# Attention scores that run on by differences of key blocks, and a last 128-column piece summed by a second product with ones

## The chip, the cores and the metric

The kernel runs on one core of a Trainium2 chip, as a single launch. The metric is device microseconds of that core, lower is better. Its engines are called PE (TensorE matrix products; PEld is its weight load), DVE (VectorE), ACT (ScalarE), POOL (GpSimd) and SP (SyncE, which issues the DMAs). Each works through its own list of instructions in order, and semaphores make one wait for another.

## The reference

An input x of 2 x 1024 x 128 goes through a branch (a gated linear recurrence whose states make queries and keys of an attention over all positions) and beside it through four decoder layers. The branch is not touched by the change. What each decoder layer computes:

```python
h = _rms(x, ln1_w[l])
q, k, v = h @ wq, h @ wk, h @ wv            # 16 query heads, 4 key heads, 64 wide
q = q * cos + _rot_half(q) * sin            # k likewise
scores = einsum('bhqd,bhkd->bhqk', q, k) / sqrt(64) + causal_bias
h = (softmax(scores) @ v) @ wo
x = clip(x + h, -100, 100)
h = _rms(x, ln2_w[l])
probs = softmax(h @ wr); topv, topi = top_k(probs, 2)       # 8 experts
for e in range(8):
    out = out + comb[..., e] * ((silu(h @ wg[e]) * (h @ wu[e])) @ wd[e])
x = clip(x + out, -100, 100)
```

Everything is float32.

## The kernel before, in words

A layer is one program block: 160 attention steps, then 32 half visits of the experts.

**Steps.** `PAIRS` lists 32 pairs of heads for each layer: batch, half of the 512 + 512 = 1024 queries (`qc`), key heads, and so on. A pair of the first half has three steps, one of the second half seven; each step takes one block of 128 keys against up to 512 queries. The diagonal blocks see fewer queries (512, 384, 256), and the last step of a pair, the "double" step, takes the last two key blocks together, in 256 columns each. `score(s)` (L1199) forms the scores with keys on the partitions, 512 columns for each of the two heads. Queries and keys are split into a high and a low part (`q_hi`, `q_lo`, `k_hi`, `k_lo`), so a block is three products, and a fourth (L1229, `shift`) subtracts the row maximum. All go into one pair of PSUM banks, so `score(s)` waits for the exponentials of step s-1 (L1128, ACT), which read it. POOL masks the diagonal blocks (L1038); DVE adds the first head's probabilities into `prob_sum` (L917) and POOL the second's (L1050); PE multiplies them with the values (`mix`, L1249), two steps later. After the pair, products with ones sum `prob_sum` over the keys (`denominators`, L801), ACT forms the reciprocal, and POOL scales (L1057).

**Units.** Between score and mix of a step PE does units: projections of keys, queries and values of coming pairs (L745, L752), and the coarse scores (L765), whose maxima DVE takes (L563, L565), a transpose (L806) turns, and `shift_rows` (L473, SP) carries into `shift`. `schedule()` (L195) gives each step its units by credits, which come from the columns of each step (`spans`). All engines walk through the steps with fixed lags.

**Keys and queries** go the same way ("rope"): ACT copies the projection (`raw`, L646), SP swaps its rows by four DMAs (L461), DVE multiplies with the cosines (L515), POOL with the sines and adds (`sines`, L522, L525), ACT casts the high part (`high`, L538), DVE subtracts the low part (`low`, L545). Three slots (`ROPES`) hold what is under way.

**Experts.** SP loads gate, up and down weights of visit v into slot v % 4 (`WRING`; `load_expert`, L447). POOL splits gate and up (`split(v)`, L1068, L1070). For each half visit i PE multiplies gate (waits for the split), up, and down (L1304), ACT does the silu (L1153), DVE the product (`gated`, L960). In half visits 18 to 30 the next layer's first key and three queries (32, 33, 34) are prepared beside them: ACT takes their raw copies at i = 19, 19, 21 and 22, POOL their sines behind split(12), split(13) and split(14), and ACT's high casts of the key and query 32 stand behind silu(21), ahead of silu(22).

## Time and profile before

| | |
|---|---|
| three runs | 3463.18, 3463.84, 3467.03 us; median 3463.84 |
| profiled execution | 3460.29 us, its span 3458.6 us |
| busy in the span | PE 3008.2 us (87%), DVE 2326.5 (67%), POOL 1675.4 (48%), ACT 1646.2 (48%) |
| the four attentions | about 550 to 1095, 1280 to 1822, 2007 to 2549, 2734 to 3279 us |
| the four expert parts | about 1095 to 1280, 1822 to 2007, 2549 to 2734, 3279 to 3447 us |

The four layers are alike in the trace to about 1%, so one of them, the second (1280 to 2007 us), is read for all. Busy is time in which an instruction runs on the engine; a row of the form "[0.62 <-POOL prob_sum L1050]" gives the idle time just before it and whose result ended it.

### The profile page before, as it was taken

What the parts mean: (1) busy time and instruction counts of PE and PEld (TensorE: products, weight loads), DVE (VectorE), ACT (ScalarE), POOL (GpSimd) and SP (SyncE); (2) the same over time, 40 slices, a digit from 0 to 9 for tenths busy, and PEclk for the clock granted to TensorE, in tenths of its full rate; (3) what the DMA queues carried; (4) which work ended last, traced back from release to release, by engine and by line L of the source; (5) the groups of instructions that cost most, each with busy time, mean ns of one, the idle gap of its engine ahead of it and who ended that gap; (6) DMA issues with size and microseconds to landing.
All of it is one profiled execution on the core that took longest, in us unless ns stands there. A gap on an engine that the chain in (4) does not pass through costs nothing. (4 is left out here: it accounts for less than half of the span.)

```text
span 3458.6 us, 52182 instructions
## 1 busy us (share of the span) xinstructions
PE 3008.2 (87%) x17704; PEld 1627.1 (47%) x17704; DVE 2326.5 (67%) x4702; ACT 1646.2 (48%) x2175; POOL 1675.4 (48%) x1746
## 2 busy tenths in 40 slices
PE   5777866988989998999988989899889898989898
PEld 2223223444445864444447744444458544444477
DVE  6436335886886558877875667868856688777654
ACT  4774863444545335455543344455443344454431
POOL 0000005677755228677662256776642376776521
PEclk9998987999999999999999999999999999999999
DMA  2000012001000111001000120010001200100011
GB/s 57 2 11 1 3 26 55 17 20 25 17 12 19 41 54 26 15 22 30 7 16 28 41 53 16 20 28 14 10 19 46 56 17 17 32 20 10 4 33 48
DMA packets 87078, 85.36 MB, mean 25 GB/s; under 512 B 17824, under 2 KB 64032, under 8 KB 86816
## 3 DMA queue, kind: packets, MB, share of 16 engines
q1 hardware_dynamic: 86816, 82.02, 9.2%
q8 instruction: 145, 2.38, 0.3%
q14 instruction: 117, 0.96, 0.1%
HBM read 36.35 MB, written 2.10 MB: 11 GB/s over the span
## 5 line engine op out<-in xcount | busy, mean ns | idle before, releaser
L1128 ACT ACTIVATE probs<-banks 128x1024 f32<-128x1024 f32 (+1 forms) x512 | 496.2, 969 | 508.6 <-PE banks L1229 494.1
L1050 POOL TENSOR_TENSOR prob_sum<-prob_sum,probs 128x512 f32<-128x512 f32 (+3 forms) x640 | 679.2, 1061 | 27.6 <-POOL prob_sum L1050 17.3
L917 DVE TENSOR_TENSOR prob_sum<-prob_sum,probs 128x512 f32<-128x512 f32 (+3 forms) x640 | 577.5, 903 | 132.0 <-POOL probs L1038 59.9
L1249 PE MATMUL banks<-probs,values 128*64 128x512 f32 (+3 forms) x2560 | 508.1, 493 | 0.0
L563 DVE TENSOR_REDUCE earlier<-banks 128x1 f32<-128x512 f32 x512 | 328.0, 681 | 131.0 <-PE banks L765 130.4
L1057 POOL TENSOR_TENSOR mixed<-mixed,recip 128x512 f32<-128x512 f32 x128 | 169.9, 1327 | 446.3 <-ACT recip L661 446.3
L765 PE MATMUL banks<-k_hi,q_hi 64*128 64x512 f32 (+3 forms) x1536 | 321.8, 415 | 64.2 <-DVE maxima L565 17.8
L565 DVE CUSTOM_DVE_ANT_0 unused<-banks,causal 128x128 f32<-128x128 f32 (+3 forms) x512 | 229.4, 484 | 168.0 <-PE banks L765 159.3
L522 POOL TENSOR_TENSOR swapped<-swapped,sin 128x512 f32<-128x512 f32 x160 | 222.2, 1389 | 209.3 <-DMA swapped<-raw 209.2
L1219 PE MATMUL banks<-q_hi,k_hi 64*128 64x512 f32 (+2 forms) x1536 | 289.8, 400 | 38.8 <-PEq L436 15.2
L960 DVE TENSOR_TENSOR probs<-banks,mixed 128x1024 f32<-128x1024 f32 x128 | 156.7, 1224 | 243.0 <-ACT mixed L1153 114.8
L1038 POOL TENSOR_SCALAR_AFFINE_SELECT probs<-probs 128x256 f32<-128x256 f32 x448 | 246.0, 562 | 149.5 <-ACT probs L1128 144.4
L765 PEld LDWEIGHTS banks<-k_hi,q_hi 64*128 64x128 f32 x1536 | 151.0, 190 | 354.4 <-issue 205.0
L1153 ACT ACTIVATE mixed<-banks 128x1024 f32<-128x1024 f32 x128 | 131.5, 1027 | 373.5 <-PE banks L1269 373.2
L565 DVE CUSTOM_DVE_ANT_0 unused<-banks,causal,earlier 128x128 f32<-128x128 f32 (+3 forms) x512 | 260.6, 545 | 58.4 <-PE banks L765 42.8
L1249 PEld LDWEIGHTS banks<-probs,values 128*64 128x64 f32 x2560 | 151.3, 138 | 226.3 <-issue 171.4
L1219 PEld LDWEIGHTS banks<-q_hi,k_hi 64*128 64x128 f32 x1536 | 141.4, 189 | 236.9 <-issue 146.9
L1219 PE MATMUL banks<-q_hi,k_lo 64*128 64x512 f32 (+2 forms) x1536 | 252.7, 350 | 0.0
L1304 PEld LDWEIGHTS banks<-wd,probs 128*128 128x128 f32 x2048 | 245.4, 191 | 14.0 <-issue 6.1
L1219 PE MATMUL banks<-q_lo,k_hi 64*128 64x512 f32 (+2 forms) x1536 | 251.9, 350 | 0.0
L1229 PE MATMUL banks<-shift,shift_one 64*128 64x512 f32 (+1 forms) x1280 | 251.0, 385 | 0.0
L1304 PE MATMUL banks<-wd,probs 128*128 128x128 f32 x2048 | 250.6, 276 | 0.0
(184 smaller groups left out, 5053.9 us busy)
## 6 DMA issues: line engine op xcount, KB each, us to landing
swapped<-raw SPq DMA_DIRECT2D x640, 64.0 KB, 2.0
wgu<-in_wg_dram SPq DMA_DIRECT2D x64, 128.0 KB, 2.1
wgu<-in_wu_dram SPq DMA_DIRECT2D x64, 128.0 KB, 2.3
wd<-in_wd_dram SPq DMA_DIRECT2D x64, 128.0 KB, 2.3
shift<-maxrow SPq DMA_DIRECT2D x256, 2.0 KB
wq<-in_wq_pairs_dram SPq DMA_DIRECT2D x4, 512.0 KB, 3.6
wo<-in_wo_pairs_dram SPq DMA_DIRECT2D x4, 512.0 KB, 3.6
mixed<-in_x_dram SPq DMA_DIRECT2D x2, 512.0 KB, 5.0
```

The source lines that it names most:

```text
L522: pool.tensor_tensor(to, to, m.sin[:, rope_positions(plan.ropes[r])], ALU.mult).then_inc(m.s_sin, 1)
L563: dve.reduce_max(m.earlier[:, i, qb:qb + 1], bank[:, 0:HALF], AX.X).then_inc(m.s_max, 1)
L565: dve.tensor_tensor_reduce(out=m.unused[i][:, 0:keys], in0=bank[:, 0:keys], in1=m.causal[:, HALF - keys:HALF], scale=1.0, scalar=m.earlier ...
L765: mm = pe.matmul(m.bank[plan.banks[n][i]][:, 0:keys], m.q_hi[q_slot(h)][rows, qb * P:(qb + 1) * P], m.k_hi[k_slot(kh)][rows, gp, 0:keys], ...
L917: dve.tensor_tensor(to, to, m.probs[s % PROBS][:, 0, column:column + HALF - q0], ALU.add).then_inc(m.s_add_v, 1)
L1038: pool.affine_select(out=part, in_=part, compare_op=ALU.is_ge, fill=0.0, base=0, pattern=[[0, 2], [1, P]], channel_multiplier=-1).then_inc ...
L1050: pool.tensor_tensor(to, to, m.probs[s % PROBS][:, 1, column:column + HALF - q0], ALU.add).then_inc(m.s_add_p, 1)
L1128: act.activation(to[:, :, q0:HALF], scores[:, :].rearrange("p (k q) -> p k q", k=2)[:, :, q0:HALF], ACT.Exp, scale=1.0 / math.sqrt(HD)).th ...
L1219: pe.matmul(scores[:, i * HALF + column:i * HALF + column + HALF - q0], stationary[rows, gp, t % 4 * P:(t % 4 + 1) * P], moving[rows, q0:H ...
L1229: mm = pe.matmul(to, m.shift_one[rows, :], shift, start=False, stop=True, skip_group_check=True)
L1249: mm = pe.matmul(heads[i * HD:(i + 1) * HD, q0:HALF], m.values[k_slot(kh)][:, (kt + x) % 4, g * HD:(g + 1) * HD], probs[:, i, column:colum ...
L1304: mm = pe.matmul(m.down_bank[:, tt * C:(tt + 1) * C], m.act_in[i % 2][:, tt * P:(tt + 1) * P], m.wd[:, n % WRING, f, :], start=(f == 0 and ...
```

## The change

Scores of a pair run on in PSUM: the shift is put in once, at the first step (`seed`), and each later step adds the products of the queries with the difference between this key block and the one before (`d_hi`, `d_lo`). So the shift product of the later steps is gone. The double step adds 256 columns of differences and puts the last block apart, in 128 columns (a seed and three products with `k_hi` and `last_lo`); its exponentials are 768 wide, where they were 1024. The last block's probabilities are no longer added on DVE and POOL: the denominators get a second product with ones, of 128 columns.

For each key, POOL forms the differences behind its rope (subtractions of 384 and 128 columns, or copies of 128), ACT casts their high part (`high_step`), and DVE takes two low parts, of 128 and 512 columns. The maxima instruction L565 writes the output that nobody reads back into its PSUM bank, where it wrote to a tile in SBUF. Expert weights have two slots where they had four, the down weights are loaded apart (`load_down`), and the transfers of the next layer stand at other places of SP's list.

```diff
-WRING = 4
+WRING = 2
...
+def first_column(s):
+    return min(column for _, _, column in products(s))
...
-        return [(0, q0, 0), (1, q0 + P, q0 + P)]
+        return [(0, q0, q0), (1, q0 + P, q0 - P)]
...
-    spans = [HALF - first_query(s) * (not is_double(s)) for s, _ in slots]
+    spans = [HALF - first_column(s) for s, _ in slots]
...
+def load_down(sp, m, d, layer, v):
+    i, e = v % WRING, VISITS[v][1]
+    sp.dma_start(m.wd[:, i, :, :], d["wd"][layer, e].rearrange("(j p) c -> p j c", p=P)).then_inc(m.s_down_load[i], 16)
...
-        sp.wait_ge(m.s_rotated, r - ROPES + 1)
+        before = plan.ropes[r - ROPES]
+        sp.wait_ge(m.s_low if before[0] == "key" else m.s_rotated, r - ROPES + 1)
...
-    pool.tensor_tensor(m.rotated[r % ROPES][:, :], m.rotated[r % ROPES][:, :], to, ALU.add).then_inc(m.s_rotated, 1)
+    rotated = m.rotated[r % ROPES]
+    pool.tensor_tensor(rotated[:, :], rotated[:, :], to, ALU.add).then_inc(m.s_rotated, 1)
+    if plan.ropes[r][0] == "key":
+        kh, gp = plan.ropes[r][1:3]
+        k = plan.key_number(r)
+        pool.wait_ge(m.s_rotated, r + 1)
+        if kh % 2 == 0:
+            if k:
+                pool.wait_ge(m.s_diff, 2 * k)
+            pool.tensor_copy(m.carry[:, gp, :], rotated[:, HALF - P:HALF]).then_inc(m.s_carry, 1)
+        pool.tensor_tensor(m.swapped[r % ROPES][:, P:HALF], rotated[:, P:HALF], rotated[:, 0:HALF - P], ALU.subtract).then_inc(m.s_diff, 1)
+        if kh % 2:
+            if plan.keys_carried(r):
+                pool.wait_ge(m.s_carry, plan.keys_carried(r))
+            pool.tensor_tensor(m.swapped[r % ROPES][:, 0:P], rotated[:, 0:P], m.carry[:, gp, :], ALU.subtract).then_inc(m.s_diff, 1)
+        else:
+            pool.tensor_copy(m.swapped[r % ROPES][:, 0:P], rotated[:, 0:P]).then_inc(m.s_diff, 1)
...
+def high_step(act, m, plan, r):
+    if plan.ropes[r][0] == "key":
+        k = plan.key_number(r)
+        act.wait_ge(m.s_diff, 2 * (k + 1))
+        act.copy(differences_of(m, plan.ropes[r])[0], m.swapped[r % ROPES][:, :]).then_inc(m.s_diff_high, 1)
 def low(dve, m, plan, r):
     hi, lo = rope_target(m, plan.ropes[r])
     dve.wait_ge(m.s_high, r + 1)
-    dve.tensor_tensor(lo, m.rotated[r % ROPES][:, :], hi.bitcast(F32), ALU.subtract).then_inc(m.s_low, 1)
+    if plan.ropes[r][0] == "query":
+        dve.tensor_tensor(lo, m.rotated[r % ROPES][:, :], hi.bitcast(F32), ALU.subtract).then_inc(m.s_low, 1)
+    else:
+        k = plan.key_number(r)
+        step_hi, step_lo, last_lo = differences_of(m, plan.ropes[r])
+        if plan.ropes[r][1] % 2 == 0:
+            dve.wait_ge(m.s_carry, plan.keys_carried(r))
+        dve.tensor_tensor(last_lo, m.rotated[r % ROPES][:, HALF - P:HALF], hi[:, HALF - P:HALF].bitcast(F32), ALU.subtract).then_inc(m.s_last_low, 1)
+        dve.wait_ge(m.s_diff_high, k + 1)
+        dve.tensor_tensor(step_lo, m.swapped[r % ROPES][:, :], step_hi.bitcast(F32), ALU.subtract).then_inc(m.s_low, 1)
...
-                dve.tensor_tensor_reduce(out=m.unused[i][:, 0:keys], in0=bank[:, 0:keys], in1=m.causal[:, HALF - keys:HALF],
+                dve.tensor_tensor_reduce(out=bank[:, 0:keys], in0=bank[:, 0:keys], in1=m.causal[:, HALF - keys:HALF],
...
-            mm = pe.matmul(to[i * HD:(i + 1) * HD, :], m.ones[:, :], m.prob_sum[h % 3][:, i, :], start=True, stop=True)
+            pe.matmul(to[i * HD:(i + 1) * HD, :], m.ones[:, :], m.prob_sum[h % 3][:, i, :], start=True, stop=False)
+        _, q0, column = products(last_step(h))[1]
+        for i in range(2):
+            mm = pe.matmul(to[i * HD:(i + 1) * HD, q0:HALF], m.ones[:, :], m.probs[last_step(h) % PROBS][:, i, column:column + HALF - q0],
+                           start=False, stop=True)
...
-                    transfers(sp, m, plan, {13: next_units()[0:5], 14: next_units()[5:7], 15: next_units()[7:14]}.get(v, ()))
-                sp.wait_ge(m.s_down_unit, FCH * (v - WRING + 1))
+                    transfers(sp, m, plan, {11: next_units()[0:5], 12: next_units()[5:7], 13: next_units()[7:8]}.get(v, ()))
+                sp.wait_ge(m.s_w_lo, v - WRING + 1)
                 load_expert(sp, m, d, layer, v)
+                if v > WRING:
+                    sp.wait_ge(m.s_down_unit, FCH * (v - WRING))
+                    load_down(sp, m, d, layer, v - 1)
+            sp.wait_ge(m.s_down_unit, FCH * (len(VISITS) - WRING))
+            load_down(sp, m, d, layer, len(VISITS) - 1)
             if not last:
-                transfers(sp, m, plan, next_units()[14:])
+                transfers(sp, m, plan, next_units()[8:])
...
-                for x, q0, column in products(s):
-                    if kt > 1:
-                        dve.wait_ge(m.s_add_v, adds_until(s - 1) + x)
-                    to = m.prob_sum[h % 3][:, 0, q0:]
-                    dve.tensor_tensor(to, to, m.probs[s % PROBS][:, 0, column:column + HALF - q0], ALU.add).then_inc(m.s_add_v, 1)
+                _, q0, column = products(s)[0]
+                if kt > 1:
+                    dve.wait_ge(m.s_add_v, adds_until(s - 1))
+                to = m.prob_sum[h % 3][:, 0, q0:]
+                dve.tensor_tensor(to, to, m.probs[s % PROBS][:, 0, column:column + HALF - q0], ALU.add).then_inc(m.s_add_v, 1)
...
-                q0 = 0 if is_double(s) else first_query(s)
+                q0 = first_column(s)
...
                 for n in units_at(s):
                     scalar_unit(act, m, plan, n)
+                for r in ropes_at(s - HIGH_LAG):
+                    high_step(act, m, plan, r)
...
                 if i == 22:
+                    high_step(act, m, plan, ropes)
                     scalar_unit(act, m, plan, place["query", LAYER_PAIRS + 2])
...
-                terms = ((m.k_hi[kh], m.q_hi[slot]), (m.k_hi[kh], m.q_lo[slot]), (m.k_lo[kh], m.q_hi[slot]))
-                blocks = [(kt, HALF // 2, 0), (kt + 1, HALF // 2, HALF // 2)] if is_double(s) else [(kt, first_query(s), first_query(s))]
-                for x, (stationary, moving) in enumerate(terms):
-                    for t, q0, column in blocks:
-                        for i in range(2):
-                            rows = slice(HD * i, HD * (i + 1))
-                            pe.matmul(scores[:, i * HALF + column:i * HALF + column + HALF - q0], stationary[rows, gp, t % 4 * P:(t % 4 + 1) * P],
-                                      moving[rows, q0:HALF], start=(x == 0 and t == kt), stop=False, skip_group_check=True)
-                for i in range(2):
-                    rows = slice(HD * i, HD * (i + 1))
-                    if is_double(s):
-                        shift = m.shift[h % SHIFTS][rows, HALF // 2:HALF].unsqueeze(1).broadcast_to([HD, 2, HALF // 2])
-                        to = scores[:, i * HALF:(i + 1) * HALF].rearrange("p (k q) -> p k q", k=2)
-                    else:
-                        shift = m.shift[h % SHIFTS][rows, blocks[0][1]:HALF]
-                        to = scores[:, i * HALF + blocks[0][1]:(i + 1) * HALF]
-                    mm = pe.matmul(to, m.shift_one[rows, :], shift, start=False, stop=True, skip_group_check=True)
+                kh, t = k_slot(kh), kt % 4
+                q_hi, q_lo, rows_of = m.q_hi[slot], m.q_lo[slot], [slice(HD * i, HD * (i + 1)) for i in range(2)]
+                def seed(q0, column):
+                    for i, rows in enumerate(rows_of):
+                        pe.matmul(scores[:, i * HALF + column:i * HALF + column + HALF - q0], m.shift_one[rows, :], m.shift[h % SHIFTS][rows, q0:HALF],
+                                  start=True, stop=False, skip_group_check=True)
+                def add_products(terms, q0, column):
+                    for stationary, moving in terms:
+                        for i, rows in enumerate(rows_of):
+                            mm = pe.matmul(scores[:, i * HALF + column:i * HALF + column + HALF - q0], stationary[rows, :], moving[rows, q0:HALF],
+                                           start=False, stop=True, skip_group_check=True)
+                    return mm
+                keys = slice(t * P, (t + 1) * P)
+                step_hi, step_lo = m.d_hi[kh][:, gp, keys], m.d_lo[kh][:, gp, keys]
+                if kt == 0:
+                    seed(0, 0)
+                mm = add_products(((step_hi, q_hi), (step_hi, q_lo), (step_lo, q_hi)), first_query(s), first_query(s))
+                if is_double(s):
+                    q0, column = products(s)[1][1:3]
+                    k_hi, k_lo = m.k_hi[kh][:, gp, HALF - P:HALF], m.last_lo[kh][:, gp, :]
+                    seed(q0, column)
+                    mm = add_products(((k_hi, q_hi), (k_hi, q_lo), (k_lo, q_hi)), q0, column)
                 mm.then_inc(m.s_scores, 1)
```

In the order in which instructions stand on PE, the last two steps of a second-half pair in the first layer are, before (names of the kernel; "x2" are the two heads):

```order
L765 MATMUL banks<-k_hi,q_hi 128x512 x2
L1219 MATMUL banks<-q_hi,k_hi 128x384 x2
L1219 MATMUL banks<-q_lo,k_hi 128x384 x2
L1219 MATMUL banks<-q_hi,k_lo 128x384 x2
L1229 MATMUL banks<-shift,shift_one 128x384 x2
L765 MATMUL banks<-k_hi,q_hi 128x256 x2
L1249 MATMUL banks<-probs,values 64x512 x2
L1219 MATMUL banks<-q_hi,k_hi 128x256 x4
L1219 MATMUL banks<-q_lo,k_hi 128x256 x4
L1219 MATMUL banks<-q_hi,k_lo 128x256 x4
L1229 MATMUL banks<-shift,shift_one 128x512 x2
```

and now:

```order
L1310 MATMUL banks<-q_hi,d_hi 128x384 x2
L1310 MATMUL banks<-q_lo,d_hi 128x384 x2
L1310 MATMUL banks<-q_hi,d_lo 128x384 x2
L826 MATMUL banks<-k_hi,q_hi 128x512 x2
L1344 MATMUL banks<-probs,values 64x512 x2
L1310 MATMUL banks<-q_hi,d_hi 128x256 x2
L1310 MATMUL banks<-q_lo,d_hi 128x256 x2
L1310 MATMUL banks<-q_hi,d_lo 128x256 x2
L1303 MATMUL banks<-shift,shift_one 128x128 x2
L1310 MATMUL banks<-q_hi,k_hi 128x128 x2
L1310 MATMUL banks<-q_lo,k_hi 128x128 x2
L1310 MATMUL banks<-q_hi,last_lo 128x128 x2
```

The shift product has left the 384-column step, and the double step has changed from four passes over 512 columns for each head to three over 256 and four over 128.

On SP, where the experts of one layer end (the last loads, `wgu` and `wd`, and the transfers of the next layer's key and queries, `swapped`), before:

```order
L451 DMA wd<-in_wd_dram 128x2x128
L461 DMA swapped<-raw 32x512 x8
L449 DMA wgu<-in_wg_dram 128x256
L450 DMA wgu<-in_wu_dram 128x256
L451 DMA wd<-in_wd_dram 128x2x128
L461 DMA swapped<-raw 32x512 x4
L449 DMA wgu<-in_wg_dram 128x256
L450 DMA wgu<-in_wu_dram 128x256
L451 DMA wd<-in_wd_dram 128x2x128
L461 DMA swapped<-raw 32x512 x4
```

and now, the loads being those of visits 11, 12, 13, 14 and 15:

```order
L489 DMA swapped<-raw 32x512 x8
L472 DMA wgu<-in_wg_dram 128x256
L473 DMA wgu<-in_wu_dram 128x256
L478 DMA wd<-in_wd_dram 128x2x128
L489 DMA swapped<-raw 32x512 x4
L472 DMA wgu<-in_wg_dram 128x256
L473 DMA wgu<-in_wu_dram 128x256
L478 DMA wd<-in_wd_dram 128x2x128
L489 DMA swapped<-raw 32x512 x4
L472 DMA wgu<-in_wg_dram 128x256
L473 DMA wgu<-in_wu_dram 128x256
L478 DMA wd<-in_wd_dram 128x2x128
```

The transfers stood ahead of the loads of visits 13, 14 and 15; now those of the key and query 32 stand ahead of load 11, that of query 33 ahead of load 12, and that of query 34 ahead of load 13.

On POOL at the same place, with what each row waits for, before (split(12) is the first two rows, then the key's sines, query 32's, split(13), query 33's):

```order
L1068 CAST q_hi<-wgu 128x512 [waits up,expert0]
L1070 TENSOR_TENSOR q_lo<-wgu,q_hi 128x512 [waits w_hi]
L522 TENSOR_TENSOR swapped<-swapped,sin 128x512 [waits swap0]
L525 TENSOR_TENSOR rotated<-rotated,swapped 128x512 [waits cos,sin]
L522 TENSOR_TENSOR swapped<-swapped,sin 128x512 [waits swap1]
L525 TENSOR_TENSOR rotated<-rotated,swapped 128x512 [waits cos,sin]
L1068 CAST q_hi<-wgu 128x512 [waits up,expert1]
```

and now:

```order
L1146 CAST q_hi<-wgu 128x512 [waits up,expert0]
L1148 TENSOR_TENSOR q_lo<-wgu,q_hi 128x512 [waits w_hi]
L550 TENSOR_TENSOR swapped<-swapped,sin 128x512 [waits swap0]
L554 TENSOR_TENSOR rotated<-rotated,swapped 128x512 [waits cos,sin]
L562 COPY carry<-rotated 128x128 [waits diff,rotated]
L563 TENSOR_TENSOR swapped<-rotated 128x384
L569 COPY swapped<-rotated 128x128
L550 TENSOR_TENSOR swapped<-swapped,sin 128x512 [waits swap1]
L554 TENSOR_TENSOR rotated<-rotated,swapped 128x512 [waits cos,sin]
L1146 CAST q_hi<-wgu 128x512 [waits up,expert1]
```

The three rows of the differences have come between the key's sines and query 32's; split(12) still stands ahead of all of them.

## Rows read from the trace of the kernel before

**Rows 1.** Windows of one attention and one expert part: length; PE, PEld, DVE, ACT, POOL busy; clock.
```profile
1280.00:1822.00 542.00, 491.54 (x2945) 233.59 (x2945) 412.76 (x857) 266.40 (x375) 371.92 (x388) 0.97 0.10 24
1822.00:2007.00 185.00, 169.86 (x999) 140.97 (x997) 109.82 (x251) 61.45 (x73) 45.29 (x45) 0.98 0.12 32
```

**Rows 2.** Waits of PE in the second layer's attention: us, times, longest.
```profile
PE banks L806 <- DVE maxima L565: 20.6, 11, 7.0
PE banks L801 <- POOL prob_sum L1050: 5.2, 6, 1.9
```

**Rows 3.** PE timeline, a full step and denominators: start, duration, instruction, idle before.
```profile
1545.68 0.40 PE L1219 MATMUL banks<-q_hi,k_lo 64*128 64x512 f32 x2
1545.91 0.39 PE L1229 MATMUL banks<-shift,shift_one 64*128 64x512 f32 x2
1546.92 1.08 PE L801 MATMUL banks<-prob_sum,ones 128*64 128x512 f32 x4 [0.62 <-POOL prob_sum L1050]
1547.81 0.63 PE L1249 MATMUL banks<-probs,values 128*64 128x512 f32 x2
```

**Rows 4.** PE timeline, a double step.
```profile
710.08 0.50 PE L1219 MATMUL banks<-q_hi,k_hi 64*128 64x256 f32 x4
...
710.88 0.39 PE L1229 MATMUL banks<-shift,shift_one 64*128 64x512 f32 x2
711.14 0.50 PE L765 MATMUL banks<-k_hi,q_hi 64*128 64x512 f32 x2
```

**Rows 5.** Groups by line and shape, whole run: busy us, mean ns, idle before.
```profile
L917 DVE TENSOR_TENSOR prob_sum<-prob_sum,probs 128x128 f32<-128x128 f32 x128 | 101.6, 794 | 4.4
L1050 POOL TENSOR_TENSOR prob_sum<-prob_sum,probs 128x384 f32<-128x384 f32 x128 | 147.5, 1152 | 8.1 <-POOL prob_sum L1050 7.8 <-PE banks L1249 0.3
L1050 POOL TENSOR_TENSOR prob_sum<-prob_sum,probs 128x128 f32<-128x128 f32 x128 | 68.0, 531 | 10.0
L538 ACT CAST k_hi<-rotated 128x512 fp32r<-128x512 f32 x32 | 19.9, 620 | 51.6 <-POOL rotated L525 51.6
L1249 PE MATMUL banks<-probs,values 128*64 128x128 f32 x512 | 50.5, 276 | 0.0
L563 DVE TENSOR_REDUCE earlier<-banks 128x1 f32<-128x512 f32 x512 | 328.0, 681 | 131.0 <-PE banks L765 130.4
L565 DVE CUSTOM_DVE_ANT_0 unused<-banks,causal,earlier 128x512 f32<-128x512 f32 x128 | 90.8, 746 | 25.3 <-PE banks L765 22.4
```

**Rows 6.** ACT timeline at the turn to the third layer: silu(22).
```profile
1948.66 1.03 ACT L1153 ACTIVATE mixed<-banks 128x1024 f32<-128x1024 f32 x1 [2.87 <-PE banks L1269]
```

**Rows 7.** SP's DMA issues at the same turn.
```profile
1944.29 2.41 SPq L461 DMA_DIRECT2D swapped<-raw  x4
1952.60 0.33 SPq L449 DMA_DIRECT2D wgu<-in_wg_dram  x1
1952.97 0.43 SPq L450 DMA_DIRECT2D wgu<-in_wu_dram  x1
1953.46 0.43 SPq L451 DMA_DIRECT2D wd<-in_wd_dram  x1
```

**Rows 8.** POOL timeline, a split and the sines of a query behind it.
```profile
1956.05 0.61 POOL L1068 CAST k_hi<-wgu 128x512 fp32r<-128x512 f32 x1 [5.25 <-DMA wd<-in_wd_dram]
1956.74 1.27 POOL L1070 TENSOR_TENSOR k_lo<-wgu,k_hi 128x512 fp32r<-128x512 f32 x1
1958.15 1.56 POOL L522 TENSOR_TENSOR swapped<-swapped,sin 128x512 f32<-128x512 f32 x1
1959.79 1.28 POOL L525 TENSOR_TENSOR rotated<-rotated,swapped 128x512 f32<-128x512 f32 x1
```

**Rows 9.** Four microseconds behind a stop of PE: PE's busy time and its clock, 0.50.
```profile
1756.00:1760.00 4.00, 3.04 (x6) 0.88 (x7) 2.10 (x6) 0.27 (x1) 0.00 (x0) 0.50 0.00 1
```

**Rows 10.** PE timeline in that stretch.
```profile
1757.26 1.98 PE L1249 MATMUL banks<-probs,values 128*64 128x512 f32 x4
...
1762.60 1.08 PE L1249 MATMUL banks<-probs,values 128*64 128x512 f32 x4
```

More of the change, by code:

```diff
@@ L115, in adds_until @@
 def adds_until(s):
-    return sum(len(products(k)) for k in range(s + 1) if STEPS[k][1] > 0)
+    return sum(STEPS[k][1] > 0 for k in range(s + 1))
 def last_step(h):
@@ L272, in rope_count, with key_number, keys_carried, rope_of_key @@
         return self.ropes.index(unit) + 1 if unit in self.ropes else 0
+    def key_number(self, r):
+        return sum(unit[0] == "key" for unit in self.ropes[:r])
+    def keys_carried(self, r):
+        return sum(unit[0] == "key" and unit[1] % 2 == 0 for unit in self.ropes[:r + 1])
+    def rope_of_key(self, k):
+        return [r for r, unit in enumerate(self.ropes) if unit[0] == "key"][k]
     def shifts_until(self, h):
@@ L1203, in score @@
                 if kt == 0:
[L1205 to L1207 removed]
+                    ropes = [plan.rope_count(("query", h)), *(plan.rope_count(("key", 2 * b + x, gp)) for x in range(qc + 1))]
+                    if max(ropes):
+                        pe.wait_ge(m.s_low, max(ropes))
+                    if max(ropes[1:]):
+                        pe.wait_ge(m.s_last_low, plan.key_number(max(ropes[1:])))
                     if plan.shifts_until(h):
@@ L1931, in semaphores @@
     m.s_scratch = [m.sem(f"scratch{i}") for i in range(2)]
+    m.s_down_load = [m.sem(f"down_load{i}") for i in range(WRING)]
     m.s_expert = [m.sem(f"expert{i}") for i in range(WRING)]
```

51 lines of the change are left out of this document (33 added, 18 removed).

## The prediction

> **What bounds the kernel now.** I read the windows of one layer first. In its attention PE is busy 491.5 of 542 us, 0.907 of the time, at a clock of 0.97; DVE follows with 412.8, POOL with 371.9, ACT with 266.4 [rows 1]. In the expert part PE is busy 169.9 of 185 us [rows 1]. So PE sets the pace in both, and what is taken from it should come back nearly whole, as long as no other engine takes its place. The waits of PE come second: of what little it waits in an attention, the most is for the row maxima (20.6 us in 11 waits, one of 7.0), then for POOL's sums (5.2) [rows 2]. The second bound therefore lies with DVE and POOL, at places, not throughout. The timelines, third, give the price of single steps; those of ACT, SP and POOL at the turn of a layer show which result each waits for there.
>
> **PE.** One pair of 512-column products follows the other after 1545.91 - 1545.68 = 0.23 us [rows 3]; by its columns one of 384 takes 0.17. The double step runs from 710.08 to 711.14, 1.06 us for four passes [rows 4]. A second-half pair loses the shift product of four full steps (4 x 0.23 = 0.92) and of the 384-column step (0.17). Its double step goes from 4 x 512 to 3 x 256 + 4 x 128 = 1280 columns a head: by columns 0.34 less; I take 0.25, since there are more short products and the first of a group costs more than the rest (1.06 - 3 x 0.24 = 0.34). Against this stands the second product with ones: 128 columns of plain float32 took 0.276 in the mix, and a quarter of the denominators, (1547.81 - 1546.92) / 4, is 0.22 [rows 3, 5]; I take 0.27. A second-half pair thus gains 0.92 + 0.17 + 0.25 - 0.27 = 1.07 us, a first-half pair, which has one 384-column step and one double step, 0.17 + 0.25 - 0.27 = 0.15. Sixteen of each make 19.5 us a layer; at PE's share of 0.907, 17.7 of it reaches the end.
>
> **DVE and POOL.** The adds of 128 columns go: 794 ns on DVE and 531 on POOL, one per pair [rows 5]. In second-half pairs, where PE is bound, I count nothing. In the short first-half pairs the sums follow each other closely; there between nothing and 0.79 x 16 = 12.7 us can come back, and I take 0.4 a pair, 6 us. The exponentials of a double step shrink by a quarter; ACT, half idle, hides it.
>
> **Keys.** Eight keys a layer (32 of them in [rows 5]; seven within an attention) get work added. POOL has a subtraction of 384 columns and 128 more: by the sums of the same shapes 1.15 + 0.53 = 1.68 us [rows 5]. ACT has a second cast, 0.62, which stands in its list with the exponentials and waits for POOL; DVE one of 128 columns more, 0.79 by the same group. If all hides, the price is nothing; if all three follow one another in the way of a score, 3.1. ACT already waits 51.6 / 32 = 1.6 us for POOL at each key's cast [rows 5], so POOL is late at just these places, and the new cast waits behind more of POOL's work. I take 1.6, about the middle: 7 x 1.6 = 11.2 us a layer. The sums that are queued behind the differences on POOL are what PE already waits for [rows 2].
>
> Attention: -17.7 - 6 + 11.2 = -12.5 a layer, -50 for four. The credits move units among steps too (the coarse products most of all); no row prices this, and I leave it at nothing, with some 10 us either way in the range.
>
> **The maxima's output.** L565 writes into PSUM where it wrote to SBUF, 1024 times. No row shows DVE writing to PSUM. The nearest: with its second input and its write the instruction takes 746 ns at 512 columns, a reduction that reads the same bank and writes nothing of that size 681 [rows 5]. The write can cost or give back no more than about that difference, 65 ns, which is 67 us of DVE over the run, half of it perhaps in PE's way; I take 0, as the pass over the columns is what its time goes into. The Trainium skill speaks against me here: "Perfetto Trace Analysis", section Optimizing Scalar/DVE Operations, gives DVE an overhead of some 60 ns for an access to SBUF and 125 for PSUM. No run here shows it yet; by that rule, an estimate, 1024 x 65 ns = 67 us of DVE would be added, and with half of it on the path the sum would be 33 us higher.
>
> **The turn of a layer, three times.** Here I expect a new stop. Before, load 12 was done long ahead, and split(12) and the sines behind it were early enough. Now load 12 stands on SP behind the transfer of query 33, POOL's split(12) waits for load 12, the sines of the key and of query 32 stand behind split(12), and ACT's casts of both stand ahead of silu(22). PE cannot go on without silu(22). I add up what rows give: the transfer's issue starts at 1944.29 and takes 2.41, to 1946.70; the two loads' issue 0.33 + 0.43, to 1947.46 [rows 7]. From the end of the last issue (1953.46 + 0.43) to POOL's first instruction with the weights (1956.05) it is 2.16 [rows 7, 8]: 1949.62. The split takes until the sines begin 1958.15 - 1956.05 = 2.10: 1951.72; sines and add 1959.79 + 1.28 - 1958.15 = 2.92: 1954.64 [rows 8]; the differences 1.68: 1956.32; query 32's sines 2.92: 1959.24; its cast 0.62 [rows 5]: 1959.86. Before, silu(22) began at 1948.66 [rows 6]: 11.2 us later. Query 34's transfer now waits for the key's low parts, and load 13, split(13), query 33's sines and its cast ahead of silu(24) stand behind it; that gives about 1 us more. Lastly, PE that has stopped for so long comes back slow: after its wait for the maxima the clock was 0.50, half of the upper level, and 3.04 us of its 4 were busy; the same mix took 1.98 there and 1.08 later [rows 9, 10]. Half of 3.04 is 1.5. Together 13.7 us, in three turns 41. If some of the cover is still there the price falls to nothing; if the second stop is as long as the first, it is 22 a turn.
>
> The rest of the expert part I cost at nothing: two slots are enough as long as POOL splits a visit ahead, and the down weights come later than before but two visits ahead of their use. The first key, in the block ahead of the layers, costs its 1.68 and little more once: 2.
>
> **Sum.** -50 + 41 + 2 = -7 on the profiled 3460.29: 3453. The median of the runs lies 3.55 above the profiled execution, so 3457 by that; the PE term I have rounded down at each step (the 0.34 of the double step by its columns), which is worth up to 0.09 x 32 x 4 = 11 us, and I give it 2. Forecast 3455, 3435 to 3475 on its own. A measurement of this kernel can tell some 0.2%, 7 us, from no change.
>
> **Rivals.**
> Slower, by the keys: each key holds the exponentials for the whole 3.1 us, since POOL's chain and ACT's cast are in one line with them and the next score waits for the exponentials. Then 1.5 x 28 = 42 is added: 3497. For it speaks ACT's existing wait of 1.6 at a key; against it that a POOL sum can wait for two steps without a mix waiting. The kernel is slower than before from a price of 1.6 + 9 / 28 = 1.9 a key.
> The write into PSUM costs the 65 ns, half of it on the path: 3455 + 33 = 3488. For it the waits for the maxima; against it that the instruction's time grows with its columns.
> The PE time doesn't reach the end, so the change doesn't do what it says: scores wait for exponentials, sums and maxima, and only half of 19.5 comes back: 0.41 x 19.5 x 4 = 32 more: 3487. Against it PE's share of 0.907.
> No stop at the turn: SP is far enough ahead, or the casts are not waited for; then 41 come off: 3414. Against it the order of the lists, in which each piece stands behind the other.
>
> **Chances.** Forecast 0.42, keys 0.15, PSUM write 0.08, hidden PE time 0.10, no stop 0.20, anything else 0.05. Of the forecast's own 0.42, 0.23 lie below 3457, 0.11 within 7 us of 3464, 0.08 above; the three slow cases give 0.03 of theirs to no change. With the no-stop case and 0.02 of the rest, faster is 0.45, the same 0.15, slower 0.40. The range that leaves out no more than 2 in 10 goes from 3408 to 3500.
>
> **What would show it.** The windows of an attention should be 10 to 15 us shorter, with about 20 us less of PE busy and a wait of ACT for POOL's differences at each key. At the turn silu(22) should stand behind some 10 us of idle ACT and PE, released by POOL's rotated, with the clock at 0.50 behind it. The mean of the maxima instruction should stay at 746 ns for 512 columns. I am wrong if the expert parts are as long as before, if PE's waits in the attention grow by what its busy time falls, or if the maxima instruction's mean moves by tens of ns.

## The result, and the profile after

The changed kernel takes 3485.83 us (median of 5 runs, 3478.76 to 3491.83); the kernel before takes 3464.11 beside it. The ratio is 1.0056, 95% interval 1.0039 to 1.0073: it is slower, by some 20 us. The forecast was 3455, faster than before, so the sign was wrong. The time lies outside the forecast's own 3435 to 3475, and inside the wide range of 3408 to 3500 that takes in the rivals. The profiled execution took 3487.18 us.

The head of the page after (span; busy time by engine):

```profile
span 3485.3 us, 51827 instructions
PE 2966.7 (85%) x17448; PEld 1609.6 (46%) x17448; DVE 2263.5 (65%) x4606; ACT 1640.1 (47%) x2207; POOL 1663.1 (48%) x1698
```

PE is busy 41.5 us less and the kernel lasts 26.7 us longer. To see where, the run is cut at ACT's silus, which mark the same places in both programs. Times in us; an attention runs from silu(31) of one layer to silu(0) of the next (the first from 550 us), a turn from silu(21) to silu(31):

| | attention 1 | 2 | 3 | 4 | turn 1 | 2 | 3 |
|---|---|---|---|---|---|---|---|
| before | 549.6 | 555.6 | 555.6 | 558.9 | 55.3 | 55.1 | 55.6 |
| after | 542.0 | 547.8 | 551.6 | 551.5 | 72.9 | 73.1 | 72.8 |

The attentions gained 26.8 where 50 was forecast; the three turns lost 52.8 where 41 was. All else agrees within 1 us.

**The turn.** ACT's timeline, second layer (answers to [rows 6]; start, duration, instruction, idle before):

```profile
1945.34 1.03 ACT L1235 ACTIVATE mixed<-banks 128x1024 f32<-128x1024 f32 x1 [4.78 <-PE banks L1364]
...
1957.91 0.62 ACT L582 CAST k_hi<-rotated 128x512 fp32r<-128x512 f32 x1 [10.59 <-POOL rotated L554]
1962.01 0.62 ACT L582 CAST q_hi<-rotated 128x512 fp32r<-128x512 f32 x1 [3.48 <-POOL rotated L554]
1962.53 1.02 ACT L1235 ACTIVATE mixed<-banks 128x1024 f32<-128x1024 f32 x1
...
1970.31 1.02 ACT L1235 ACTIVATE mixed<-banks 128x1024 f32<-128x1024 f32 x1 [5.77 <-PE banks L1364]
1975.68 0.62 ACT L582 CAST q_hi<-rotated 128x512 fp32r<-128x512 f32 x1 [4.34 <-POOL rotated L554]
1976.20 1.01 ACT L1235 ACTIVATE mixed<-banks 128x1024 f32<-128x1024 f32 x1
1986.42 1.03 ACT L1235 ACTIVATE mixed<-banks 128x1024 f32<-128x1024 f32 x1 [9.20 <-PE banks L1364]
```

SP's issues there (answers to [rows 7]):

```profile
1946.86 3.48 SPq L489 DMA_DIRECT2D swapped<-raw  x4
1950.39 0.58 SPq L472 DMA_DIRECT2D wgu<-in_wg_dram  x1
1951.01 0.46 SPq L473 DMA_DIRECT2D wgu<-in_wu_dram  x1
```

POOL's timeline, split(12) and the last of the sines behind it (answers to [rows 8]):

```profile
1953.37 0.61 POOL L1146 CAST q_hi<-wgu 128x512 fp32r<-128x512 f32 x1 [9.71 <-DMA wgu<-in_wu_dram]
...
1960.72 1.26 POOL L554 TENSOR_TENSOR rotated<-rotated,swapped 128x512 f32<-128x512 f32 x1
```

And two windows, in the stop and behind it (answers to [rows 9], columns as in [rows 1]):

```profile
1953.00:1963.00 10.00, 0.00 (x0) 0.00 (x0) 0.00 (x0) 1.61 (x3) 8.31 (x9) 0.61 0.03 8
1964.00:1969.00 5.00, 4.36 (x20) 4.23 (x21) 3.46 (x10) 0.54 (x2) 0.00 (x0) 0.52 0.22 51
```

The stop stands as it was worked out: transfer, load, split behind the load, sines behind the split, casts, silu(22). Silu(21) to silu(22) was 5.9 and is 17.2: 11.3 more, where the sum gave 11.2. That the sizes agree so closely is luck: the transfer and the two loads took 4.6 us to issue (1946.86 to 1951.47), 1.4 more than the rows of before gave, and the load's way to POOL and POOL's steps behind it were shorter by nearly as much. PE does nothing for those 10 us and has a clock of 0.52 behind them. What was too small is the rest: silu(24) waits for query 33's cast in the same way, and silu(25) comes 10.2 behind silu(24), where it was 5.7. DVE has the low part of query 33 and two maxima behind that cast, and PE stops another 3.3 us for these maxima:

```profile
1976.33 1.76 DVE L598 TENSOR_TENSOR q_lo<-rotated,q_hi 128x512 fp32r<-128x512 f32 x1 [2.84 <-ACT q_hi L582]
1979.24 0.79 PE L826 MATMUL banks<-k_hi,q_hi 64*128 64x512 f32 x2 [3.32 <-DVE maxima L626]
```

**The attention.** PE's waits in the second layer (answers to [rows 2]):

```profile
PE banks L873 <- DVE maxima L626: 17.4, 10, 6.2
PE banks L1344 <- ACT mixed L1189: 11.7, 4, 4.6
PE banks L863 <- POOL prob_sum L1128: 8.1, 4, 4.5
```

The wait for `mixed` is new (0.2 us in the second layer before): the first mix of a pair waits until ACT has copied the heads of the pair before. One such place, over ACT, POOL and PE:

```profile
1307.92 0.62 ACT L582 CAST k_hi<-rotated 128x512 fp32r<-128x512 f32 x1 [1.96 <-POOL rotated L554]
...
1308.20 1.44 POOL L563 TENSOR_TENSOR swapped<-rotated 128x384 f32<-128x384 f32 x1
...
1309.96 0.62 ACT L590 CAST d_hi<-swapped 128x512 fp32r<-128x512 f32 x1 [0.94 <-POOL swapped L569]
1310.49 0.58 ACT L1189 COPY mixed<-banks 128x512 f32<-128x512 f32 x1
...
1311.21 1.98 PE L1344 MATMUL banks<-prob_sum,values 128*64 128x512 f32 x4 [3.69 <-ACT mixed L1189]
```

ACT stands behind POOL's differences with the copy of the heads queued after its second cast, and PE's mix, when it runs, takes 1.98, the half-clock time of [rows 10]. Of PE's 3.69 us here only ACT's 0.94 for the differences and the 0.5 of its second cast are new work on the key; the 1.96 ahead of them are for the key's sines.

The double step is shorter by 0.21 us, where 0.25 was taken (answers to [rows 4]): 572.78 - 571.93 = 0.85 where it was 1.06.

```profile
571.93 0.38 PE L1310 MATMUL banks<-q_hi,d_hi 64*128 64x256 f32 x2
...
572.78 0.27 PE L826 MATMUL banks<-k_hi,q_hi 64*128 64x128 f32 x2
```

And the windows of three attentions (answers to [rows 1]):

```profile
1281.00:1828.90 547.90, 486.12 (x2938) 233.54 (x2938) 403.38 (x848) 267.41 (x386) 373.61 (x380) 0.95 0.09 23
2018.40:2570.00 551.60, 489.50 (x2937) 234.04 (x2937) 401.10 (x848) 267.58 (x386) 372.60 (x380) 0.94 0.09 23
2758.90:3310.40 551.50, 488.63 (x2937) 234.74 (x2938) 403.38 (x848) 267.35 (x386) 373.15 (x380) 0.94 0.09 21
```

PE's clock was 0.97 and is 0.94 to 0.95, so busy time no longer compares. I therefore split each attention in windows of 2 us: PE's work at full speed is busy time x clock, what the clock costs is busy time x (1 - clock), and the rest is idle. Summed over the four attentions of a profiled execution, in us, with the experiments below:

| | length | work at full speed | cost of the clock | idle |
|---|---|---|---|---|
| before | 2219.7 | 1935.8 | 62.2 | 221.7 |
| after | 2192.9 | 1850.7 | 93.8 | 248.3 |
| e1 turn | 2191.0 | 1850.6 | 93.1 | 247.3 |
| e3 in place | 2230.6 | 1932.9 | 68.3 | 229.4 |
| e5 no POOL part | 2155.3 | 1850.6 | 78.1 | 226.6 |
| e6 keyless | 2155.2 | 1849.7 | 95.1 | 210.4 |
| e9 keyless, old order | 2166.6 | 1856.3 | 81.3 | 228.8 |
| e13 sums alone | 2188.0 | 1833.1 | 95.8 | 259.0 |
| e14 product alone | 2202.3 | 1955.7 | 63.3 | 183.5 |
| e12 seeds | 2224.3 | 1908.2 | 97.0 | 219.2 |

PE's work fell by 85 us; 32 of that went into a lower clock and 27 into idle time. Each row is one execution, and executions of one kernel differ by several us: e5's is the fastest of its four runs (3396.62, the others up to 3401.04), e6's the slowest of its four (3396.36, the others down to 3387.18), and e12's took 3466.36 us, 9 above its median.

### The profile page after: what moved, and what is told of

It is laid out like the page before. It is cut to its first block and busy times, and to the rows that moved or that the text cites. A ratio compares the mean times of both kernels' runs of the same rounds, so it can differ in the third digit from the quotient of the medians.

```text
span 3485.3 us, 51827 instructions
## 1 busy us (share of the span) xinstructions
PE 2966.7 (85%) x17448; PEld 1609.6 (46%) x17448; DVE 2263.5 (65%) x4606; ACT 1640.1 (47%) x2207; POOL 1663.1 (48%) x1698
## 5 line engine op out<-in xcount | busy, mean ns | idle before, releaser
L1208 ACT ACTIVATE probs<-banks 128x768 f32<-128x768 f32 (+1 forms) x512 | 469.4, 917 | 395.9 <-PE banks L1310 386.5
L1128 POOL TENSOR_TENSOR prob_sum<-prob_sum,probs 128x512 f32<-128x512 f32 (+2 forms) x512 | 593.8, 1160 | 17.0 <-POOL prob_sum L1128 13.7
L993 DVE TENSOR_TENSOR prob_sum<-prob_sum,probs 128x512 f32<-128x512 f32 (+2 forms) x512 | 497.8, 972 | 118.0 <-POOL probs L1116 48.6
L626 DVE CUSTOM_DVE_ANT_0 banks<-banks,causal 128x128 f32<-128x128 f32 (+3 forms) x512 | 241.6, 512 | 182.4 <-PE banks L826 174.7
L626 DVE CUSTOM_DVE_ANT_0 banks<-banks,causal,earlier 128x128 f32<-128x128 f32 (+3 forms) x512 | 262.8, 554 | 84.0 <-PE banks L826 70.5
L1310 PE MATMUL banks<-q_hi,d_hi 64*128 64x512 f32 (+2 forms) x1280 | 272.3, 420 | 15.1 <-ACT probs L1208 11.1
L1310 PE MATMUL banks<-q_lo,d_hi 64*128 64x512 f32 (+2 forms) x1280 | 240.5, 370 | 0.0
L1310 PE MATMUL banks<-q_hi,d_lo 64*128 64x512 f32 (+2 forms) x1280 | 240.1, 369 | 0.0
L1923 ACT ACTIVATE weights<-banks 128x1024 f32<-128x1024 f32 x256 | 235.4, 1141 | 8.8 <-PE banks L1936 8.8
L554 POOL TENSOR_TENSOR rotated<-rotated,swapped 128x512 f32<-128x512 f32 x160 | 225.3, 1408 | 19.5 <-DVE rotated L543 7.7
```

The source lines that it names most:

```text
L554: pool.tensor_tensor(rotated[:, :], rotated[:, :], to, ALU.add).then_inc(m.s_rotated, 1)
L626: dve.tensor_tensor_reduce(out=bank[:, 0:keys], in0=bank[:, 0:keys], in1=m.causal[:, HALF - keys:HALF], scale=1.0, scalar=m.earlier[:, i, ...
L993: dve.tensor_tensor(to, to, m.probs[s % PROBS][:, 0, column:column + HALF - q0], ALU.add).then_inc(m.s_add_v, 1)
L1128: pool.tensor_tensor(to, to, m.probs[s % PROBS][:, 1, column:column + HALF - q0], ALU.add).then_inc(m.s_add_p, 1)
L1208: act.activation(to[:, :, q0:HALF], scores[:, :].rearrange("p (k q) -> p k q", k=2)[:, :, q0:HALF], ACT.Exp, scale=1.0 / math.sqrt(HD)).th ...
L1310: mm = pe.matmul(scores[:, i * HALF + column:i * HALF + column + HALF - q0], stationary[rows, :], moving[rows, q0:HALF], start=False, stop ...
```

## The experiments

All with five rounds; ratios are against the kernel before on the same chip.

**e1: the transfers behind the loads.**

```diff
-                    transfers(sp, m, plan, {11: next_units()[0:5], 12: next_units()[5:7], 13: next_units()[7:8]}.get(v, ()))
                 sp.wait_ge(m.s_w_lo, v - WRING + 1)
                 load_expert(sp, m, d, layer, v)
+                if not last:
+                    transfers(sp, m, plan, {12: next_units()[0:5], 13: next_units()[5:7], 14: next_units()[7:8]}.get(v, ()))
```

> The changed kernel with the transfers of the next layer's key and queries put behind the loads of visits 12, 13 and 14 instead of ahead of those of 11, 12 and 13. Theory (the turn's stop is the load behind the transfer, the split behind the load, the sines behind the split): from silu(21) to silu(31) it takes about 55 to 60 us again, where it took 73, so 45 to 52 us come off in three turns: about 3437. Rival (the later start of the key's differences and two weight slots cost the same by themselves): no more than 20 come off, 3466 or more.

3433.69 us, ratio 0.9921 (0.9907 to 0.9934). The turns take 55.5, 55.8 and 55.6 again; the attentions are as in the changed kernel. ACT there, second layer:

```profile
1928.51 0.64 ACT L582 CAST q_hi<-rotated 128x512 fp32r<-128x512 f32 x1
1932.02 1.03 ACT L1235 ACTIVATE mixed<-banks 128x1024 f32<-128x1024 f32 x1 [2.87 <-PE banks L1364]
```

The cast of query 32 no longer waits, and silu(22) waits for PE alone, 2.87 us as before. The stop was the order of SP's list, all 52 us of it, and without it the change is 0.8% faster than before. This kernel is the base of most that follow.

**e2 and e3: where the maxima's output goes.** e3 is the kernel before with one operand changed; e2 the changed kernel with the output in the tile of the norms.

```diff
-                dve.tensor_tensor_reduce(out=m.unused[i][:, 0:keys], in0=bank[:, 0:keys], in1=m.causal[:, HALF - keys:HALF],
+                dve.tensor_tensor_reduce(out=bank[:, 0:keys], in0=bank[:, 0:keys], in1=m.causal[:, HALF - keys:HALF],
```

> The changed kernel with the unread output of the maxima written to an SBUF tile again (the tile of the norms, with the bank kept only in the steps where that tile is in use). Theory P (writing to PSUM costs): the read of the accumulator behind each falls from 140 ns to 81, DVE is busy some 60 us less, and half of it, about 30, comes off: 3456. Theory K (the loss in the attention is the keys' differences): DVE's busy time falls as well, but the time by less than 7: 3479 or more.

> The kernel before with nothing changed but the unread output of the maxima, written into the PSUM bank. Theory P: the read of the accumulator goes from 81 to 140 ns, and the time up by about 30: 3494. Theory K: DVE is busy 60 us more and the time stays within 7 of 3464.

e2: 3484.11, ratio 1.0063 (1.0051 to 1.0076), as the changed kernel. e3: 3475.07, ratio 1.0040 (1.0027 to 1.0053), 12 us slower than before: between the two theories. The row behind it in the kernel before (busy us, mean ns):

```profile
L565 DVE DVE_READ_ACCUMULATOR2_ANT maxima<- 128x1 f32 x1024 | 82.8, 81 | 0.0
```

and in e3:

```profile
L565 DVE DVE_READ_ACCUMULATOR2_ANT maxima<- 128x1 f32 x1024 | 142.7, 139 | 0.0
...
L565 DVE CUSTOM_DVE_ANT_0 banks<-banks,causal,earlier 128x512 f32<-128x512 f32 x128 | 91.3, 754 | 17.7 <-PE banks L765 14.2
```

The instruction of this form has gone from 746 ns [rows 5] to 754 (forms that do not read `earlier` gained 26 to 28), but the read of its accumulator, which stands behind each, from 81 to 139: I had looked at the first row only. These times overlap, however. DVE's timeline, before and in e3:

```profile
1518.79 0.68 DVE L565 CUSTOM_DVE_ANT_0 unused<-banks,causal 128x512 f32<-128x512 f32 x1
1519.40 0.07 DVE L565 DVE_READ_ACCUMULATOR2_ANT maxima<- 128x1 f32 x1
1519.40 0.68 DVE L565 CUSTOM_DVE_ANT_0 unused<-banks,causal 128x512 f32<-128x512 f32 x1
...
1524.22 0.13 DVE L565 DVE_READ_ACCUMULATOR2_ANT maxima<- 128x1 f32 x1
1524.22 0.72 DVE L565 CUSTOM_DVE_ANT_0 banks<-banks,causal 128x512 f32<-128x512 f32 x1
1524.87 0.13 DVE L565 DVE_READ_ACCUMULATOR2_ANT maxima<- 128x1 f32 x1
```

The next instruction starts together with the read, so a longer read does not hold DVE. The time from the start of the instruction to the start of its read, a mean over 128 places each, is 673 ns in both kernels for 512 columns with `earlier`; for 512 without it is 612 before and 631 in e3. DVE's busy time in the whole run rises from 2326.5 to 2342.9 us, by 16 and not by the 60 of both theories. Of these 16 us, or of maxima that are ready later, 12 reach the end: PE's wait for the maxima in the third layer is 23.8 us where it was 20.7. Which of the two it is, is not shown. In e2 the reads' mean falls from 140 to 90 ns, and nothing comes off.

**e4: ACT's second cast a step later.**

```diff
                 if s < STEP_COUNT:
                     exponentials(s)
+                for r in ropes_at(s - HIGH_LAG - 1):
+                    high_step(act, m, plan, r)
                 for r in ropes_at(s - HIGH_LAG):
                     high(act, m, plan, r)
                 for n in units_at(s):
                     scalar_unit(act, m, plan, n)
-                for r in ropes_at(s - HIGH_LAG):
-                    high_step(act, m, plan, r)
```

> The changed kernel with ACT's cast of a key's differences moved within ACT's list: one step later, behind that step's exponentials, where it stood behind the units of the step before. Theory K: ACT no longer waits there for POOL, PE's waits for the copy of the heads (11.7 us in the second layer) go, and with the clock that they cost 8 to 12 us come off each attention: 3440 to 3455. Theory P: within 7 of 3486.

3487.03, ratio 1.0080 (1.0066 to 1.0094): no gain. In the third layer PE's wait for the heads' copy fell from 12.3 to 7.6 us, but the one for POOL's sums rose from 7.7 to 12.0. The wait only moved.

**e5 and e6: what the keys cost.** e5 is e1 without POOL's differences; e6 also without ACT's second cast and DVE's extra low part.

```diff
-        pool.tensor_tensor(m.swapped[r % ROPES][:, P:HALF], rotated[:, P:HALF], rotated[:, 0:HALF - P], ALU.subtract).then_inc(m.s_diff, 1)
...
-        act.wait_ge(m.s_diff, 2 * (k + 1))
-        act.copy(differences_of(m, plan.ropes[r])[0], m.swapped[r % ROPES][:, :]).then_inc(m.s_diff_high, 1)
+        act.wait_ge(m.s_rotated, r + 1)
+        act.copy(differences_of(m, plan.ropes[r])[0], m.rotated[r % ROPES][:, :]).then_inc(m.s_diff_high, 1)
```

> The kernel of e1 (3433.7 us) without POOL's part of a key's differences: ACT casts the key itself a second time, DVE's two low parts stay, and so the scores sum keys in place of differences (the exponentials' scale is made small to keep the sums in range; the output is not the reference's). Theory K (POOL's 1.7 us a key hold ACT, the sums and PE): 6 to 10 us come off each attention, 3394 to 3410. Rival (the price of a key is ACT's and DVE's extra instructions, or there is none): within 7 of 3434.

> The kernel of e1 without any of the added work on keys: no differences, no second cast, no extra low part; the running sums add the keys' own products (scale and output as in e5). What is left of the change is the running sums, the 128-column product with ones, the output in PSUM and the two weight slots. Theory K with the prediction's PE term: an attention takes 555.6 - 17.7 - 6 + 3 (the PSUM write, e3) = 535: 3382 for the whole. Rival (the saved PE time does not come back, the keys are cheap): an attention stays over 545, 3420 or more.

e5: 3400.78, ratio 0.9816 (0.9803 to 0.9829), 33 us less than e1. e6: 3393.12, ratio 0.9795 (0.9780 to 0.9810), 41 less (44 by the ratios). A key costs 41 / 28 = 1.45 us, most of it POOL's. PE's waits in e5's second layer:

```profile
PE banks L1327 <- ACT mixed L1172: 9.7, 4, 4.1
...
PE banks L846 <- POOL prob_sum L1111: 2.7, 2, 2.1
```

The wait for POOL's sums has gone from 8.1 to 2.7, that for the heads' copy only from 11.7 to 9.7. So the copy's wait is not POOL's alone, and not the keys' alone either: in the second layer it is 5.6 us with no added work on keys (e6), 8.1 with it but the old order of units (e7), and 0.7 with neither (e9). Of the table's difference to e1, 15 us are clock and 21 idle in e5; in e6 all of it is idle time (37), and the clock costs 2 more. But with the keys at no cost at all an attention still takes 539 to 541 and not 535.

**e7: the order of the units.**

```diff
-    spans = [HALF - first_column(s) for s, _ in slots]
+    spans = [HALF - first_query(s) * (not is_double(s)) for s, _ in slots]
```

> The kernel of e1 with the columns from which the credits of units are worked out set back to those of before, so that coarse products and projections stand at the steps where they stood. If the moved units (key 1:1 twenty steps earlier among them) are what eats the gain, 10 to 25 us come off: 3410 to 3424. If not, within 7 of 3434.

3452.24, ratio 0.9968 (0.9955 to 0.9980): 18.5 us slower than e1 (16 by the ratios), which neither case had. The new order helps; PE's waits for the maxima are 24.8 us of the third layer with the old one, 17.4 with the new.

**e8 and e11: repairs.** e11 is e1 with e4's move and POOL's differences behind the sum of their step; e8 has e2's output in SBUF besides.

```diff
                 if 0 <= s - ADD_LAG < STEP_COUNT and STEPS[s - ADD_LAG][1] > 0:
                     add(s - ADD_LAG)
+                for r in ropes_at(s - SIN_LAG):
+                    differences(pool, m, plan, r)
```

> The kernel of e1 with three repairs: the unread output of the maxima goes to SBUF as in e2, ACT's cast of the differences stands a step later as in e4, and POOL forms the differences behind the sum of the same step instead of ahead of it. Theory K: e4 only moved the wait, since the sums behind POOL's differences still came late; with both moved, PE's waits for the heads' copy and for POOL's sums (20 us of an attention) mostly go: 3395 to 3415. If POOL's time itself is the limit there: within 7 of 3432.

> The kernel of e8 without the SBUF output, so the keys' two repairs alone. If the 15 us of e8 are the keys': 3419 to 3424. If they are the write into PSUM: 3430 or more.

e8: 3418.58, ratio 0.9872 (0.9853 to 0.9890), the fastest kernel here that leaves nothing out: 42.7 us less than before and 15 less than e1. e11: 3423.40, ratio 0.9888 (0.9871 to 0.9905). So about 10 of the 15 come from the keys; the output's 5 are within the intervals. PE's waits for the heads' copy and for POOL's sums do not go, as theory K had it: they are 8.2 and 7.6 us of e8's second layer.

**e9 and e10: the parts of the attention.** e9 is e6 with the order of e7; e10 is e1 with the 128-column adds back and no second product.

> The kernel of e6 (no added work on keys, output not the reference's) with the units at the steps of before as in e7. What is left in the attention is the running sums, the product with ones in place of the 128-column adds, and the output in PSUM. By the prediction's terms an attention takes 555.6 - 17.7 - 6 + 3 = 535: 3379. If instead the new order of the units gave back 18 (e7), the PE time and the adds are worth less than I put them at: 544 to 547 an attention, 3410 to 3420.

> The kernel of e1 with the last 128 columns added on DVE and POOL again and without the second product with ones. By the prediction's terms the product costs 0.27 x 32 x 0.9 = 8 us of PE a layer and the adds 6: within 10 of 3434, rather faster (3426). If DVE and POOL are what PE waits for, the adds cost more than the product saves: 3444 or more.

e9: 3410.22, ratio 0.9855 (0.9837 to 0.9873), 17 us slower than e6 (21 by the ratios), so the new order is worth as much here as in e7. e10: 3459.77, ratio 1.0001 (0.9987 to 1.0014), 26 us slower than e1. The adds are worth far more than the product costs.

**e12: PE work put back.**

```diff
                 if kt == 0:
-                    seed(0, 0)
+                    for _ in range(5 if qc else 1):
+                        seed(0, 0)
```

> The kernel of e1 with the seed of each second-half pair put in five times over instead of once (each overwrites the one before, so the scores are the same): 4 x 0.23 x 16 = 14.7 us of PE work at full speed are put back into each attention, all of it at first steps, where PE also waits most for the heads' copy. Theory C (part of the saved PE time went into a lower clock: 22 to 26 us of an attention where it was 15 to 16): the clock's share falls by some 5 us and the idle time too, and each attention grows by 5 to 8: 3454 to 3466. Rival (PE's work alone sets the time, the clock comes along by chance): nine tenths of the work come back, 13 an attention, 3487; the clock's share stays at 22 or more.

3457.51, ratio 0.9980 (0.9970 to 0.9991): of 4 x 14.7 = 59 us put back, 24 come out, within the range of theory C. But of its reason only half is shown: idle time fell from 247 to 219, while the clock's cost stayed (97 against 93). The row is of an execution of 3466.36 us with a mean clock of 0.943; the twelve runs went up to 0.948, so in a run at the median the clock's cost may have fallen a little. PE's work had room beside waits; that more work lifts the clock is not shown.

**e13 and e14: one part alone.** e13 has the running sums only, on the order of before; e14 is the kernel before with the second product in place of the adds.

> The running score sums alone: the kernel of e9 with the last 128 columns added on DVE and POOL as before, without the second product, and the unread output of the maxima in SBUF (mostly). No added work on keys, so the sums are of keys and the output is not the reference's. PE's work falls by (0.92 + 0.17 + 0.25) x 16 + (0.17 + 0.25) x 16 = 28 us a layer. By the prediction's rule nine tenths come back, 25 a layer: 3360. If e9 and e10 add up (12.6 a layer with the product and the PSUM write, of which the product and the adds gave 7 and the write took 3), only 9 come back: 3426.

> The kernel before with the second product with ones in place of the 128-column adds, and nothing else. By the prediction's terms it is worth nothing (8 us of PE for 6 of adds a layer): within 8 of 3463. If e10 holds here as well, 7 a layer come off: 3435.

e13: 3427.91, ratio 0.9903 (0.9889 to 0.9917): 35.5 us, 9 a layer, where the prediction's rule gives 25. By the table, of 103 us less PE work 34 went into the clock and 37 into idle time; 32 came back. PE's waits in its third layer, columns as in [rows 2]:

```profile
PE banks L844 <- DVE maxima L603: 24.9, 14, 7.5
PE banks L839 <- POOL prob_sum L1095: 5.4, 5, 1.9
PE banks L803 <- DVE maxima L603: 4.9, 7, 1.4
```

e14: 3442.02, ratio 0.9933 (0.9921 to 0.9945): 21.4 us faster than before though PE has 20 us more to do. Its idle time fell by 38 and the clock's cost stayed; PE's wait for POOL's sums in the third layer, before and in e14, went from 7.0 us to 0.9:

```profile
PE banks L801 <- POOL prob_sum L1050: 7.0, 7, 3.0
...
PE banks L802 <- POOL prob_sum L1057: 0.9, 2, 0.6
```

## Why the prediction was wrong

- The step that failed: "at PE's share of 0.907, 17.7 of it reaches the end". The work was sized well (85 us less in four attentions; the terms gave 4 x 19.5 = 78). But the share of busy time said nothing of what a saving is worth. Saved alone, the running sums' work came back by a third (e13): PE then stands idle more, most of all for DVE's maxima (24.9 us in one attention, 20.7 before), and loses more to the clock. The clock, 0.97 in [rows 1], stood in no term of the attention; in the changed kernel it cost 32 us more there. I had read it as nearly full, though busy time x (1 - clock) was already 62 us.
- The same reading made the adds too small: 6 a layer, with a product that costs as much. Alone, the exchange gives 5.4 a layer (e14), though it adds work to PE: it takes work off DVE and POOL, and PE's idle time falls.
- Keys: 1.6 us forecast, 1.45 to 1.56 measured (e6), and the mechanism was the one named: POOL's differences give 33 of the 41 us back (e5), and ACT's cast and POOL's sums queue behind them. PE's new wait for the heads' copy is only in part theirs. The rival by which a key costs 3.1 is refuted.
- The new order of units was taken at nothing; it gave back 16 to 18 us (e7). The range of some 10 us either way was too small.
- The maxima's output was taken at nothing; it costs 12 us in the kernel before (e3), where half of 67 was the rival. The sign that was named for it, the mean of the instruction's row, hardly moved (746 to 754). In the changed kernel its share is not resolved (e2, e8 against e11). The Trainium skill, "Perfetto Trace Analysis", section Optimizing Scalar/DVE Operations, which I weighed and set aside, gives 65 ns more for an access to PSUM. The trace shows 0 to 19 ns more from start to start, and 16 us more of DVE's busy time where 67 were worked out. The same section of the Trainium skill says that part of a profiled instruction overlaps with the next one; the read's 58 ns more do so here.
- The turn: right in its mechanism; the first stop's size (11.3 against 11.2) is right by errors that cancel, and the rest was too small. I put "about 1" for the second stop and 1.5 for the clock, 2.5 together; silu(22) to silu(31) grew by some 6 us a turn. 17.6 in place of 13.7 makes 12 in three turns.
- Part by part over the four attentions, forecast and measured: the running sums -102 and -36 (e13), the adds with the second product +7 and -21 (e14), the order of the units 0 and -17 (e7), the maxima's output 0 and +12 (e3), the keys +45 and +41 (e6). That is -50 forecast and -21 measured, where the attentions gained 27; each part was measured in another kernel, so they need not add up.
- The sum: 3453 + 23 less gain in the attentions + 12 at the turns = 3488, and the profiled execution took 3487.18. The rival of the hidden PE time ("only half of 19.5 comes back", 3487) came nearest, and it stood at 0.10. It is right in kind; that its time fits is luck, for it leaves out the 12 us at the turns, the adds, the order of the units and the maxima's output.

What stays open is why the clock gives less. Half-clock stretches stand behind the longest waits, but idle time does not explain the sum: e6 has less of it than the kernel before (210 against 222 us) and loses 95 us to the clock where that lost 62. Nor does less work on PE: e12 put most of it back and its execution lost 97. Attentions of one program with equal idle time differ by 4 us (e1's second and third: 21.8 and 25.3). What separates the kernels is the running sums: the thirteen that have them lost 78 to 103 us of the attentions to the clock, the three that do not (before, e3, e14) 62 to 68, and every run of the first kind had a mean granted clock of 0.933 to 0.950, of the second 0.951 to 0.958. What it is in them that does it, no run shows.

## What to carry to other kernels

A high busy share of the first engine does not make its time the price of a saving: take the part alone, once on that engine and once on the next one, before you count nine tenths. Split the span into work at full speed, cost of the clock and idle time: here every kernel with less work on PE also lost more to the clock, and no term of the forecast had that. When transfers move within one engine's list, walk the chain behind each on every queue: one order of loads and swaps cost 52 us here and hid a change that was worth 30.

## What the runs showed of the hardware

- The read of the accumulator behind the maxima's instruction takes 81 ns when that instruction writes to SBUF and 139 when it writes to PSUM (e3), but the next instruction starts together with the read, so the 58 ns are not taken from DVE. From start to start it is 673 ns at 512 columns with `earlier` in both cases, and 612 against 631 without. A group's mean time is not what an instruction costs its engine where rows overlap.
- The granted clock moved single attentions by 3 to 4 us at equal work and idle time (changed kernel, second and third: 22.1 and 26.0 us to the clock, 463.9 and 463.5 of work, 61.8 and 62.0 idle), and the five runs of the changed kernel stand in the order of their mean clocks: 3478.76 us at 0.939, 3481.08 at 0.938, 3485.83 and 3487.18 at 0.936, 3491.83 at 0.933.
